# Routing one block sooner, with the first block reordered and the block output made with tokens on partitions

**Profile.** One profiled execution on the slowest core, in us unless ns is written; L12 is line 12 of the kernel. 1 busy time (PEld: TensorE's weight loads), 2 busy tenths in 40 slices (PEclk: granted clock), 3 DMA queues, 4 the chain that ended last, 5 costly groups with the idle time before them and its releaser, 6 DMA issues.

```text
span 430.5 us, 7290 instructions
## 1 busy us (share of the span) xinstructions
PE 369.2 (86%) x1970; PEld 280.1 (65%) x1971; DVE 238.2 (55%) x622; ACT 227.2 (53%) x421; POOL 151.2 (35%) x150
## 2 busy tenths in 40 slices
PE   1557899999899879989950499999999999999992
PEld 1345468676465636646520399999999999999840
DVE  3668877377988858758440133333333333333677
ACT  0354373675466635576520176666666666666520
POOL 3005220000000776764677024444444444444300
PEclk9989899999999998999995599999999999999997
DMA  6929800000000122146111112121212221211397
GB/s 142 266 71 273 177 0 2 1 0 2 0 0 2 45 68 94 46 131 203 45 50 50 50 46 70 56 68 56 68 56 68 56 68 50 74 56 43 108 293 210
DMA packets 50310, 34.00 MB, mean 79 GB/s; under 512 B 5876, under 2 KB 46708, under 8 KB 50293
## 3 DMA queue, kind: packets, MB, share of 16 engines
q1 hardware_dynamic: 43538, 23.71, 21.9%
q0 software_dynamic: 4352, 8.99, 6.3%
q10 hardware_dynamic: 2402, 1.10, 1.1%
HBM read 17.83 MB, written 15.95 MB: 78 GB/s over the span
## 4 chain that ended last, share of the span: by engine, by line
PE 44%; issue 23%; DMA 13%; POOL 8%; DVE 3%; ACT 0%; DVEq 0%; ACTq 0%; SPq 0%
PE bank L1269 15%; DMA slots_in<-work,slot_i 12%; POOL slots_in L982 8%; PE bank L1250 8%; PE bank L1004 5%; PE bank L1005 5%; PE bank L1006 5%; PE bank L1105 3%; PE bank L1243 2%; PE bank L1091 1%; DVE x_all L810 1%; DVE x_all L808 1%; PE bank L1068 1%; DMA slot_x<-slots_in 1%; PE bank L1040 0%
## 5 line engine op out<-in xcount | busy, mean ns | idle before, releaser
L982 POOL DMA_INDIRECT slots_in<-work,slot_i x64 | 68.0, 1062 | 113.8 <-issue 93.3
L991 POOL DMA_INDIRECT results<-work,dest x72 | 69.3, 963 | 95.8 <-DVE work L919 93.0
L1269 PEld LDWEIGHTS bank<-wdn,work 128*128 128x128 f32 x576 | 75.1, 191 | 6.0
L1269 PE MATMUL bank<-wdn,work 128*128 x576 | 75.7, 274 | 0.0
L919 DVE TENSOR_SCALAR work<-bank,row_sum 128x128 f32<-128x128 f32 x72 | 25.2, 350 | 84.0 <-PE bank L1269 82.1
L1105 PE MATMUL bank<-kern,v 128*128 128x512 f32 x128 | 60.3, 606 | 0.0
L592 ACT ACTIVATE work<-bank 128x512 f32<-128x512 f32 x72 | 43.3, 601 | 16.2 <-PE bank L1250 16.0
L598 ACT ACTIVATE work<-bank 128x512 f32<-128x512 f32 x72 | 43.1, 598 | 8.5 <-PE bank L1006 3.1
L586 ACT CAST sx_hi<-bank 128x128 fp32r<-128x128 f32 x72 | 19.0, 266 | 48.5 <-PE bank L1243 48.1
L1250 PE MATMUL bank<-cst,work 128*128 128x128 f32 x288 | 43.9, 275 | 0.0
L1105 PEld LDWEIGHTS bank<-kern,v 128*128 128x128 f32 x128 | 23.5, 197 | 22.0 <-issue 22.0
(11 more groups left out here) (162 smaller groups left out, 657.7 us busy)
## 6 DMA issues: line engine op xcount, KB each, us to landing
slots_in<-zeros SPq DMA_DIRECT2D x1, 4752.0 KB, 22.5
slot_x<-slots_in SPq DMA_DIRECT2D x36, 132.0 KB
work<-in_L_ffn_W_up SPq DMA_DIRECT2D x8, 256.0 KB, 3.1
wdn<-in_L_ffn_W_down SPq DMA_DIRECT2D x4, 512.0 KB, 7.4
wup_hi<-results SPq DMA_DIRECT2D x8, 256.0 KB, 5.1
wup_lo<-results SPq DMA_DIRECT2D x8, 256.0 KB, 5.2
out<-x_all SPq DMA_DIRECT2D x8, 256.0 KB, 3.1
results<-work,dest POOLq DMA_INDIRECT x72
```

The costliest lines, as they stand in the source:

```text
L982: pool.indirect_dma_start(slots_in, bass.IndirectOffsetOnAxis(slot_i[:, k, t:t + 1], 0), xs1[:, t, at], None, element_offset=k * 2).then_i ...
L991: pool.indirect_dma_start(results, bass.IndirectOffsetOnAxis(dest[:, at:at + 1], 0), slot_y[:, k, :], None).then_inc(returned[k], 16)
L1269: last = pe.matmul(P_Y[h][:, 0:D], hid_t[:, h, rows], wdn[:, of, c, :].rearrange("p a d -> p (a d)"), start=(c == 0), stop=(c == HC - 1))
```

**Old kernel.**

| what | before |
|---|---|
| median of 3 runs | 433.27 us (432.76 to 434.15) |
| profiled execution, its own time | 432.69 us |
| span of the profiled execution | 430.5 us |
| TensorE busy | 369.2 us (86%) |
| VectorE busy | 238.2 us (55%) |
| ScalarE busy | 227.2 us (53%) |
| GpSimd busy | 151.2 us (35%) |
| GpSimd, 64 sends of tokens | 68.0 us busy |
| mean granted TensorE clock | 0.954 |

**Computes.**

```python
xn = layernorm(x)                       # "first rows" xs1
# attention branch, one block of 512 tokens at a time
xm = layernorm(xn) * ln_w + ln_b        # "second rows" xs2
u, v, base = split(silu(xm @ uv_w.T + uv_b), [256, 512])
q, k = rope(base * gamma + beta)        # two of them
kern = relu(q @ k.T / sqrt(128) + w[distance]) ** 2
attn = (u * (kern @ v)) @ o_w.T + o_b + xn
# feed-forward branch, on all 4096 tokens
probs = sigmoid(xn @ W_router)          # 8 experts, top 2
ffn = sq_relu(xn @ W_sh_up) @ W_sh_down
ffn += sum over the 2 chosen e of weight * sq_relu(xn @ W_up[e]) @ W_down[e]
out = x + attn + ffn
```

**Patch.** Seven things are done together.

- The pieces of routing move: all eight groups are transposed one or more places earlier, the first and second choice are both made in block 1, counts and slots in block 2, the owners of the slot tiles in block 3.
- The expert weights are split two per block in blocks 3 to 6, before it was two or three in blocks 4 to 6.
- The first layer norm of groups 1 to 7 goes from VectorE to ScalarE, with a shift made by GpSimd; the power operations are split up and reordered.
- The score bias is stored as 128 rows in DRAM and read back shifted and already in order, where it was turned round by a product on TensorE.
- Block 0 is reordered: first rows, gates and the first shared products come first; some loads change queue and order.
- The block's output has tokens on partitions: four products of 128 columns in place of one of 512, and no transpose after it. Blocks 3, 5 and 7 use bank 7, the others bank 6.
- o_b is added to the rows by VectorE in an operation of its own, ahead of the block's output.

```diff
             def shared_down(b, c):
                 pe.wait_ge(sh_made, START + b * HC + (c + 1))
-                pe.matmul(P_OUT[:, :], shdn[:, c, :], sh[:, c % 2, :], start=(c == 0), stop=False).then_inc(shdn_done, 1)
+                for t in range(TB):
+                    rows = slice(t * P, (t + 1) * P)
+                    last = pe.matmul(out_bank(b)[:, rows], sh[:, c % 2, rows], shdn[:, c, :], start=(c == 0 and t == 0), stop=False)
+                last.then_inc(shdn_done, 1)
             def output(b):
                 for e in range(2):
                     pe.wait_ge(g_made, START + b * 2 + (e + 1))
-                    last = pe.matmul(P_OUT[:, :], ow[:, e * D:(e + 1) * D], g[:, e, :], start=False, stop=(e == 1))
+                    for t in range(TB):
+                        rows = slice(t * P, (t + 1) * P)
+                        last = pe.matmul(out_bank(b)[:, rows], g[:, e, rows], ow[:, e * D:(e + 1) * D], start=False, stop=(e == 1 and t == TB - 1))
                 last.then_inc(out_acc, 1)
-            def output_turned(b):
-                pe.wait_ge(out_t_made, START + b + 1)
-                ring_free("fin", b)
-                for t in range(TB):
-                    last = pe.transpose(ring("fin", b)[:, t * P:(t + 1) * P], out_t[:, t * P:(t + 1) * P], ident)
-                last.then_inc(ring_ready, 1)
...
-            def output_out(b):
-                act.wait_ge(out_acc, START + b + 1)
-                if b >= 1:
-                    act.wait_ge(ring_ready, ready("fin", b - 1))
-                act.activation(out_t, P_OUT[:, :], ACT.Identity, bias=ob_c[:, :]).then_inc(out_t_made, 1)
+            def norm(g):
+                act.wait_ge(shift_made, {1: 1, 2: 2, 3: 2, 4: 2}.get(g, 3))
+                for t in range(g * TB, g * TB + TB):
+                    last = act.activation(xs1[:, t, X0:X0 + D], x_all[:, t, :], ACT.Identity, bias=shift[:, t:t + 1], scale=inv1[:, t:t + 1])
+                last.then_inc(xs1_act, 1)
...
             def turn(b, first, last, route):                 # VectorE
                 if 0 < b < LAST:
                     gate(b - 1)
-                if not first:
-                    rotate_sum(b)
-                    v_bias(b)
+                v_bias(b)
                 qk_split(b)
...
                 if route == 1:
-                    first_norm(6)
-                    first_norm(7)
+                    routing_first()
                 if route == 2:
-                    routing_first()
+                    routing_counts()
                 if route == 3:
-                    routing_counts()
-                if route == 4:
                     routing_owners()
-                if 4 <= route < LAST:
-                    weights_lo(3 * route - 11)
+                if 3 <= route < LAST:
+                    weights_lo(2 * route - 5)
...
+                if route == 1:
+                    routing_second()
                 if route == 2:
-                    routing_second()
-                if route == 3:
                     routing_tiles()
                     routing_slots()
...
                 if not last:
                     rotate_base(b + 1)
                     first_rows_lo(b + 1)
-                if route == 2:
+                    rotate_sum(b + 1)
+                    add_rows(b)
+                if route == 1:
                     routing_weights()
...
+            def add_rows(b):
+                rows = x_all[:, b * TB:(b + 1) * TB, :]
                 dve.tensor_tensor(rows, rows, xs1[:, b * TB:(b + 1) * TB, X0:X0 + D], ALU.add).then_inc(rows_added, 1)
-                dve.wait_ge(ring_ready, ready("fin", b))
                 dve.wait_ge(rows_added, b + 1)
-                dve.tensor_tensor(rows, ring("fin", b)[:, :].rearrange("p (t d) -> p t d", t=TB), rows, ALU.add).then_inc(mixed, 1)
+                dve.tensor_tensor(rows, rows, ob_bc[:, :].unsqueeze(1).broadcast_to([P, TB, D]), ALU.add).then_inc(rows_biased, 1)
```

More of the change, by code:

```diff
@@ L249, in build @@
         LAST = B - 1
-        RING = [("x2", 0), ("base", 0), ("bsw", 0), ("x1", 0), ("rt", 0)]
+        RING = [("x1", 0), ("x2", 0), ("base", 0), ("bsw", 0), ("rt", 0)]
         for b in range(B):
[L252 to L269, removed]
+            values, up, gates, rt = [("v0", b), ("v1", b)], [("sh0", b), ("sh1", b)], [("u0", b), ("u1", b)], [("rt", g) for g in range(B)]
+            if b == 0:
+                RING += gates + up + values
+            elif b == 1:
+                RING += values + [rt[5], up[0], rt[6], up[1]] + gates + [rt[7]]
+            else:
+                RING += values + up + gates
+            RING += [("qk0", b), ("qk1", b), ("qk2", b), ("qk3", b), ("sh2", b), ("sh3", b)]
+            if b == 0:
+                RING += [rt[1], ("x2", 1), rt[2], ("base", 1), ("bsw", 1), rt[3], ("x1", 1), rt[4]]
+            elif b < LAST:
+                RING += [("x2", b + 1), ("base", b + 1), ("bsw", b + 1), ("x1", b + 1)]
         AT = {slot: n for n, slot in enumerate(RING)}
@@ L276, in ready, with out_bank @@
             return AT[name, b] + 1
-        P_AV, P_OUT, P_ROUTE = banks[4:6], banks[6], banks[7]
+        P_AV, P_ROUTE = banks[4:6], banks[7]
+        def out_bank(b):
+            return banks[6 if b < 3 or b % 2 == 0 else 7]
         P_SX, P_UP, P_HT, P_Y = (banks[0], banks[7]), banks[1:3], banks[3:5], banks[5:7]
@@ L340, in _ @@
                     sp.dma_start(to, of.rearrange("a s -> s a"), allow_slow_non_contiguous=True).then_inc(ld["turn_cols"], 16)
+            load_rows(1, FIRST, 12)
+            cols(uvb_c[:, 0:2], uv_b[0:EU].rearrange("(a p) -> p a", p=P))
+            cols(uvb_c[:, 2:3], uv_b[2 * EU:2 * EU + S].rearrange("(p a) -> p a", a=1))
+            cols(uvb_c[0:HALF, 3:4], uv_b[2 * EU + HALF:2 * EU + S].rearrange("(p a) -> p a", a=1))
+            cols(uvb_c[HALF:S, 3:4], uv_b[2 * EU:2 * EU + HALF].rearrange("(p a) -> p a", a=1))
+            sp.dma_start(cos_sin[:, :, :], consts[:, C_COS:C_W].rearrange("p (a t) -> p a t", a=2)).then_inc(ld["cos_sin"], 16)
             sp.dma_start(vb_bc[:, :], uv_b[EU:2 * EU].rearrange("(a e) -> a e", a=1).broadcast_to([P, EU])).then_inc(ld["wide"], 16)
+            load_rows(2, 12, 20)
             sp.wait_ge(ld["dist"], 16)
-            sp.dma_start(bias_t[:, :], bass.AP(by_distance.tensor, by_distance.offset, [[1, P], [1, BIAS_W]])).then_inc(ld["bias"], 16)
-            sp.dma_start(cos_sin[:, :, :], consts[:, C_COS:C_W].rearrange("p (a t) -> p a t", a=2)).then_inc(ld["cos_sin"], 16)
-            load_rows(2, 12, 20)
+            shifted = bass.AP(by_distance.tensor, by_distance.offset + P - 1, [[2 * T - 1, P], [1, BIAS_W]])
+            sp.dma_start(bias_t[:, :], shifted).then_inc(ld["bias"], 16)
             sp.dma_start(wr[:, :], w_router, allow_slow_non_contiguous=True).then_inc(ld["wr"], 16)
             load_rows(3, 20, NT)
-            sp.dma_start(ob_c[:, :], o_b.rearrange("(p a) -> p a", a=1), allow_slow_non_contiguous=True).then_inc(ld["ob"], 16)
+            sp.dma_start(ob_bc[:, :], o_b.rearrange("(a h) -> a h", a=1).broadcast_to([P, D])).then_inc(ld["ob"], 16)
             sp.dma_start(shdn[:, :, :], w_sh_down.rearrange("(c p) d -> p c d", p=P)).then_inc(ld_shdn, 16)
@@ L399, in _ @@
         def _(act):
-            for s in (base_made, out_t_made, sh_relu, sh_made, silu_b_made, ut_made, v_made):
+            for s in (base_made, sh_relu, sh_made, silu_b_made, ut_made, v_made):
                 act.sem_inc(s, START)
-            def cols(dst, src):
-                act.dma_start(dst, src, allow_slow_non_contiguous=True).then_inc(ld["cols"], 16)
             act.dma_start(ident, consts[:, C_ID:C_ID + P]).then_inc(ld["ident"], 16)
@@ L519, in turn @@
                          rot1.rearrange("p a t -> p (a t)")).then_inc(qk_hi_made, 1)
[L520 to L527, removed]
+                if route == 1:
+                    routing_copied(5)
+                shared_relu(b, 0)
+                if route == 1:
+                    routing_copied(6)
+                shared_relu(b, 1)
+                v_silu(b)
+                if not first:
                     u_silu(b)
+                if route == 1:
+                    routing_copied(7)
                 shared_square(b, 0)
@@ L531, in turn @@
                 if route == 1:
[L532 to L536, removed]
-                if 4 <= route < LAST:
[L538 to L541, removed]
+                    routing_probs()
+                if 3 <= route < LAST:
+                    weights_hi(2 * route - 5)
+                    weights_hi(2 * route - 4)
                 shared_relu(b, 2)
                 shared_relu(b, 3)
+                if route == 0:
+                    norm(1)
+                    norm(2)
+                    routing_copied(1)
                 if not last:
                     second_rows_hi(b + 1)
-                if route == 0:
-                    routing_copied(1)
                 shared_square(b, 2)
                 shared_square(b, 3)
```

(184 more changed lines are left out.)

115 lines of the change are left out of this document (43 added, 72 removed).

**Forecast.** Token sends were taken to bound the kernel, with TensorE's blocks nearly meeting them after the change; 433.3 - 24 (experts sooner) - 2 (slow clock, tail) + 2 (new waits) gave about 409 us, 8 times in 10 between 401 and 419.

**After the run.** Change in run time: -6.3%.

The changed kernel took 407.06 us (403.81 to 407.29, 4 runs) beside 433.62 us before (432.76 to 434.15): a ratio of 0.937, 95% interval 0.932 to 0.942. It is faster by 26.6 us. Three of its four runs lie between 407.0 and 407.3 us, one at 403.81; the profiled one is the slowest of them, so the profiles differ by 25.0 us of span and not by 26.6.

The account below looks back on a forecast made before the run.

Parts of the forecast that it names:

- new waits: VectorE with all routing in two blocks plus the o_b addition, ScalarE with 28 normalisations in block 0: cost 2 to 3 us.
- The experts wait for the sends, and sending one block sooner removes the wait: Before the experts: sends start near 113 us instead of 139.42, take 100, first tiles there near 216.
- second arm: TensorE's end of block 6, the other limit on the experts' start: from 222.3 us to 214 to 216.
- those 8 us: TensorE's end of block 6, sooner by 4 us from output transposes and 3 or 4 from the reordered start.
- the six groups of output transposes: On TensorE up to the end of block 6: dropping them saves 0.66 us each, 4 together.
- The reordered start: At the kernel's start, with the turning of the score bias dropped too: may give back 3 or 4 us.
- No long idle stretch ahead of the experts: At the start of the experts: without the long idle stretch ahead, 1 to 2 us of slow clock saved.
- The tail drops one addition: In the kernel's tail: one addition fewer, saving 0.70 us.

**Why the time came out as predicted, and several of its terms did not.**

The main cause of the measured outcome: before, the experts could not start until all tokens were sent, and TensorE, done with blocks 0 to 6 at 222.3 us, stood idle 19.57 us for it, until 241.83 us. The change starts the sends at 106.9 us instead of 139.4, and the experts start at 216.26 us. With the sends alone held back until one block later, all else of the change kept, the idle stretch came back (18.80 us) and the kernel took 423.5 us instead of 407.1; 16.4 of the 26.6 us hang on that alone. 409 us were predicted, with 401 to 419 as the range. The total is close partly by luck: for the start of the experts 22 us were said (24, less 2 for new waits), and 25.6 came; for the loop and the tail a gain of 2 us was said, and they lost 0.5.

- **The experts wait for the sends, and sending one block sooner removes the wait.** Right. The sends were said to begin near 113 us and began at 106.9. The prediction took one block of 26.7 us off, and one block it was (26.4 us before); but it gave the faster start of the kernel only to the blocks, and the sends had 4.5 us of it too, by the sooner output of block 1. They were said to take 100 us, and the last began 99.7 us after the first. The first tiles were said to be there near 216 us; they were there at about 211.5, by an estimate from the issue of their fetch at 209.16 and the 2.31 us that it took before. So the sends' end and the blocks' end, said to nearly meet, were 4.8 us apart.
- **The blocks on TensorE then become the second arm and end at 214 to 216 us.** Right: 214.4 us, and the experts at 216.3 where 218 was said. That the blocks bind is shown by the kernel with half of the sends left out: its last send began 4.7 us sooner, and it took 407.0 us with the experts at 216.57.
- **Of those 8 us, the six groups of output transposes give 4.** This step failed: the new form of the output gave the kernel's time nothing. With only the old form put back, transposes and all, the kernel took 406.4 us against 407.1, and its experts started 0.5 us later. A block in the middle took 24.27 us there and 24.70 with the new form, because the addition of o_b (0.69 us) stands on VectorE ahead of the gate and the value bias that TensorE waits for, and that wait grew from 0.58 to 1.23 us. The prediction took 0.66 us per group off TensorE's end as if TensorE never waited, while it named VectorE's load as a risk a few sentences later. It also counted six groups where TensorE's end at 222.3 us had a seventh, that of block 6, in front of it; what that one gave, the slow clock at the last output took back (from the start of that output to TensorE's end it was 3.42 us before and 3.78 after).
- **The reordered start gives 3 or 4 us.** Mis-sized: the output of block 0 began at 60.6 us instead of 67.9, so it gave 7.3 us. TensorE's listed waits in the first 62 us fell from 22.9 to 14.9 us (the wait for its first rows from 3.57 to 0.89 us; one of 4.98 us for the first rows of block 0 and one of 2.45 us for VectorE's biased scores are gone), and the granted clock of 0.83 between 40 and 50 us became 1.00. It did so although the router products of three more groups now come before that output. Which part of the reordering gives how much no run has separated. From the output of block 0 to that of block 6 it took 150.0 us, 150.9 before, and that small difference hides three larger ones: block 1 took 2.8 us more, blocks 2 to 5 together 5.9 us less, and the last interval 2.1 us more. The 5.9 us did not come from the form of the output, since the kernel with the old form has them too (7.0 us less than before); which of the moved pieces of VectorE's work gave them no run has separated. So the misses cancelled, which is luck: 4 + 3.5 was said; 0.9 + 7.3 came, less 0.4 at the last output.
- **No long idle stretch ahead of the experts saves 1 to 2 us of slow clock.** This failed too. The granted clock fell all the same (last section), the first expert steps ran at the low clock, and the loop took 151.6 us, before 150.5.
- **The tail drops one addition, 0.70 us.** It got shorter by 0.6 us, from 38.2 to 37.6.
- **2 to 3 us for new waits on VectorE and ScalarE.** Right in kind, and too small: together they grew by 4.1 us. TensorE's listed waits for VectorE between 62 and 200 us grew from 7.7 to 9.4 us, with the longest of them, 4.42 us, in block 1, where VectorE now does the routing weights ahead of gate and value bias. The other stands in front of the output of block 6 (2.86 us, 0.46 before), where VectorE does the rotation sum of block 7 and two additions to the rows (1.22, 0.61 and 0.69 us) ahead of the gate. With the gate put first that wait was 0.39 us, the experts started 1.9 us sooner, and the kernel took 403.3 us.

Two sizes here decide the outcome together, so that neither can be read by itself: the later of the sends' end and the blocks' end starts the experts. Before, the arms stood at 241.8 us and, by an estimate, at about 224 us: 222.3 us and the 1.9 us that lie after the change between the end of the output and the first expert step (214.4 to 216.3). So the earlier sends alone could bring about 17.6 us at most, and the rest needed the sooner end of the blocks, of which 7.3 us were there by the output of block 0; this last split is worked out from the two traces and no run has isolated it.

**What to carry to other kernels.**

Where two streams of work must both end before a stage starts, write down the end of each, and price every part of a change on the arm that it moves; a part that shortens the earlier arm shows nothing until the later one has been moved. Work taken off an engine is worth only what the engine doesn't then spend waiting: transposes removed from TensorE and paid for with one more operation on VectorE ahead of TensorE's next input gave nothing here. And at a junction of stages, put the operation that the next stage waits for ahead of the ones that have time.

**What the runs showed of the hardware.**

**The sends go at the pace of their landings in each chain.** A chain is a row of sends that each wait for the one before to land; each of the two choices is one. With the second choice left out, one chain of 32 sends in place of two with 64, the stretch from first to last start was 94.7 us in place of 99.7. In the kernel with half of the sends one starts every 2.54 us where nothing hinders it (199.41, 201.95), 0.96 us of it on GpSimd and 1.58 us waiting for the landing of the one before. In the changed kernel, with two chains side by side, two start in the same time:

```profile
197.78 0.96 POOL L984 DMA_INDIRECT slots_in<-work,slot_i  x1 [0.30 <-issue]
199.04 0.96 POOL L984 DMA_INDIRECT slots_in<-work,slot_i  x1 [0.30 <-DMA slots_in<-work,slot_i]
200.32 0.95 POOL L984 DMA_INDIRECT slots_in<-work,slot_i  x1 [0.32 <-DMA slots_in<-work,slot_i]
```

Each chain waits for its own last send, whose landing took 2.3 us at least and 2.4 in the middle. At 2.54 us each the 31 steps of the single chain would take 78.7 us, by an estimate; the rest of the 94.7 went into slower ones, with landings of up to 6.1 us. What slowed them no run has separated. The Trainium skill, in "DMA: Bandwidth & Descriptors", section "Anatomy of one DMA — SWDGE (gpsimd) path", puts the fixed cost of such a DMA at about 2.0 us, most of it the receipt of the write in the target memory. The landings here agree with the size; how much of them is the receipt no run here shows.

**After a short wait TensorE's clock was halved.** Windows of the changed kernel (columns: window, PE, PEld, DVE, ACT and POOL busy with counts, granted clock, DMA share, GB/s):

```profile
201.00:207.00 6.00, 6.00 (x28) 3.86 (x27) 3.08 (x4) 4.58 (x7) 4.55 (x5) 1.00 0.13 43
207.00:210.00 3.00, 0.75 (x7) 0.56 (x5) 2.96 (x5) 0.00 (x0) 0.72 (x1) 0.99 0.08 25
210.00:215.00 5.00, 3.78 (x16) 3.49 (x16) 1.65 (x3) 0.00 (x0) 0.00 (x0) 0.50 0.24 57
215.00:220.00 5.00, 3.04 (x8) 2.16 (x9) 1.06 (x6) 1.11 (x4) 0.00 (x0) 0.50 0.08 15
220.00:224.00 4.00, 4.00 (x16) 3.30 (x16) 1.02 (x6) 2.18 (x6) 0.00 (x0) 0.55 0.11 24
224.00:230.00 6.00, 6.00 (x46) 5.58 (x45) 1.94 (x9) 4.12 (x9) 1.91 (x2) 1.00 0.11 30
```

TensorE had been busy from 201 to 207.75 us without a gap, was idle 2.86 us, and from 210 to past 220 us the granted clock was 0.50, which is 1.2 GHz, also while it was at work; it was back at 2.4 GHz by 224. The output of block 6 took 3.78 us where it was 1.95 in the blocks before. Before the change, after 19.57 us of idle time, the clock was back by 249 us, 7 us after the start of the experts; here it was so about 8 us after theirs:

```profile
245.00:249.00 4.00, 4.00 (x19) 3.34 (x18) 0.97 (x5) 2.60 (x7) 0.00 (x0) 0.65 0.14 34
249.00:255.00 6.00, 6.00 (x47) 5.64 (x46) 2.06 (x9) 4.26 (x11) 1.92 (x2) 1.00 0.16 39
```

The low clock thus cost the expert loop about as much after a short gap as after a long one. The Trainium skill, in "TensorE: Matmul & The Clock Gate", section "What's actually happening", says that the throttled state is the default and that activity releases it. The traces agree: the first expert steps, with a wait of 0.70 us among them, began at half clock, and after 217.64 us, with no more gaps, it came back to full. With the gate put first the wait ahead of the output was 0.39 us and the clock stayed at 1.00 through it; it fell around the 3.83 us in front of the experts instead (0.50 from 214 to 218 us). After the 4.42 us of waiting in block 1 of the changed kernel it was 0.63 from 86 to 90 us and 0.94 in the 4 us after, with no second gap near.

The one faster run of the changed kernel, 403.81 us, had a mean granted clock of 0.985; the other three, at 407.0 to 407.3 us, had 0.972 to 0.974. It is the same program, so its time and the clock differ together from run to run, by 3.3 us here; where in that run the clock was higher no trace shows.
